# First constants waited for piece by piece, and the rows of B and C issued by SyncE between its own transfers

## The chip, the cores and the metric

The kernel runs on one Trainium2 chip, on all 8 cores. Each core works on 2 of the 16 images and needs nothing from the others. The metric is the time of the slowest core, in microseconds (us) on the device. The program is written by hand for each engine: TensorE (PE in the profile, its weight loads PEld), VectorE (DVE), ScalarE (ACT), GpSimd (POOL) and SyncE (SP), with semaphores between them.

## The reference

Input x is 16 x 128 x 64 x 64, float32. What is computed, with the weights' names left out where they are plain:

```python
h = _conv1x1(x, fc1_w, fc1_b)                      # 128 -> 256 channels
h = conv_general_dilated(h, dw_w, 'SAME', groups=256) + dw_b   # depthwise 3x3
h = _silu(h)
xz = _conv1x1(h, in_proj_w, in_proj_b)             # 256 -> 512
xi, z = split(xz, 2)
xi = _silu(xi)
y = _ss2d_core(xi, x_proj_w, dt_proj_w, dt_proj_b, A_log, Ds)
y = _ln_cf(y, out_norm_w, out_norm_b) * _silu(z)
y = _ln_cf(_conv1x1(y, out_proj_w, out_proj_b), norm_w, norm_b)
return _conv1x1(y, fc2_w, fc2_b) + x

# in _ss2d_core, for two directions over the 4096 tokens, 256 channels, 16 states:
dA = exp(dt_t[..., None] * A[None])
hs = hs * dA + (dt_t * x_t)[..., None] * B_t[:, :, None, :]
y_t = einsum('bkcn,bkn->bkc', hs, C_t)
```

## The kernel before

A core walks 32 steps (`walk`): 2 images x 2 directions x 8 windows of 512 tokens. A step has 16 states n. For each state, VectorE makes u = dtx * B for two halves of 128 channels (L1429) and runs the recurrence as a scan over 512 tokens for each half (L1436). ScalarE makes the decay exp(dt * A) (L1097). GpSimd multiplies h by C into hc (L1591), and TensorE adds hc, transposed, into `y_bank` (L624). For some states the roles are exchanged ("swapped"): GpSimd makes u (L1578, it writes a `decay` buffer) and ScalarE puts the decay into `u_bank` (L1117). VectorE's scans are the fixed beat of the program; all other work has a state in which it is written out: the next windows' convolution, projections and silus ("pre" units q of 256 tokens, named `early`, `late` and `finish` of a step), and the two norms, the gate and the last projection of finished windows (`post1`, `post2`).

**The first constants.** SyncE issues seven DMAs with one semaphore `s_first` (L489 to L490): `fc1_t`, the depthwise taps `dw_all` in three pieces (`DW_CUTS`: taps 0 to 2, 3 to 5, 6 to 8), and three tables of 74 rows for the bias and the edges (`split_rows`, `edge_scale`, `edge_f32`). VectorE waits for all seven, and then makes the convolution's weights `conv_w` = taps * fc1 piece by piece (L1379) and, after the first, the scaled bias rows (L1383). ScalarE and VectorE split the bias rows into three bf16 parts (L1000, L1387, L1003, L1389; `s_part` counts four). TensorE's first convolution takes the nine taps of half 0 as the pieces come, then a bias matmul with `split_w` (L638), then half 1. The second convolution follows, then the projections. SyncE's queue goes on with the halo rows of unit 0 (`pre_in(0)`: a row of zeros and 5 rows of x), twelve constants (`s_const`), the halo of unit 1 and the weights of the direction.

**The rows of B and C.** After a window's low-rank projection ScalarE stores B and C, 16 states x 512 tokens each, into a DRAM scratch (L1056, semaphore `s_bcst`). Then each pair of states is loaded with a broadcast over 128 partitions into one of four places of `bc_rows`: `load_bc` (L1058 to L1065), 8 loads a step, 256 in all. ScalarE issues them, at its even states n, for the pair n/2 + 2 (the next step's pairs 0 and 1 at n = 12 and 14). A load waits until GpSimd's hc has used the pair that had the place before (`s_hc`). VectorE and GpSimd wait on `s_bc` for it.

**SyncE's step** (L579 to L604) is a plain list, in this order: z and x of a finished window, the halo of the late unit, the stores of xi and z of the finishing unit, stores and next halo of the early unit, the window of xi two steps ahead, and the store of the output. Each waits for its own semaphores; what stands behind waits too.

## Time and profile before

| | us |
|---|---|
| median of 3 runs | 1839.61 |
| lowest, highest | 1835.74, 1840.36 |
| the profiled execution | 1836.69 |
| its span, slowest core (core 2) | 1834.7 |
| spans of the 8 cores | 1822.7 to 1834.7 |

The profile shows one execution, on its slowest core. The span runs from the first to the last instruction; the execution's own time has 2.0 us more around it. Busy time is that of the engine itself: waits, branches and the issuing of DMAs are not in it. "Idle before" is the engine's gap ahead of an instruction, with what ended it.

### The profile page before, as it was taken

To read this page: it belongs to the slowest core of one execution; us is meant where nothing else is said; L and a number is where in the kernel's file an instruction comes from. 1 tells how busy PE (TensorE), PEld (TensorE's weight loads), DVE (VectorE), ACT (ScalarE), POOL (GpSimd) and SP (SyncE) were. 2 spreads that over 40 slices of the span, in tenths; PEclk is the share of its full clock that TensorE was granted. 3 is DMA by queue.
4 is the path that set the end of the run, shared out by engine and by line. 5 is a ranking of instruction groups with operands and counts; after the bars stand their busy time and mean duration, and the time that the engine had idled before them with its cause. 6 is when DMAs were issued, how large, how long until landed. Compare 5 with 4: busy or idle time off the path is not lost.

```text
span 1834.7 us, 22875 instructions; the slowest of 8 cores (1822.7 to 1834.7 us)
## 1 busy us (share of the span) xinstructions
PE 1442.0 (79%) x7034; PEld 1098.3 (60%) x7034; DVE 1728.3 (94%) x1971; ACT 1350.8 (74%) x2513; POOL 1634.9 (89%) x824
## 2 busy tenths in 40 slices
PE   5999999999887877887878877776656776666677
PEld 4687777777665655665656565554444555445455
DVE  1779999999999999999998999999999999999996
ACT  2777878778668788888888777665556678788766
POOL 0378999999999999999999999999999899999995
PEclk9788878887679899998998887786566678878778
DMA  3666666677575656667556566455545455455451
GB/s 83 192 169 173 181 178 170 191 210 193 174 197 186 186 166 209 190 206 184 171 194 197 185 201 185 170 195 172 171 176 185 156 188 191 173 193 178 175 189 58
DMA packets 102381, 327.49 MB, mean 179 GB/s; under 512 B 35926, under 2 KB 53472, under 8 KB 69492
## 3 DMA queue, kind: packets, MB, share of 16 engines
q10 hardware_dynamic: 38912, 270.55, 45.9%
q1 hardware_dynamic: 63348, 55.50, 10.8%
q8 instruction: 55, 0.90, 0.2%
q14 instruction: 66, 0.54, 0.1%
HBM read 302.95 MB, written 23.07 MB: 178 GB/s over the span
## 4 chain that ended last, share of the span: by engine, by line
POOL 26%; issue 23%; DVE 20%; PE 16%; ACT 11%; DMA 2%; ACTq 1%; DVEq 0%; SPq 0%; POOLq 0%
POOL hc L1591 17%; DVE h L1436 14%; DVE u_bank L1429 5%; PE post_bank L634 5%; PE y_bank L624 5%; POOL decay L1578 4%; ACT decay L1097 3%; POOL dt L1563 2%; POOL dtx L1573 2%; ACT gated L1172 1%; PE pre_bank L668 1%; ACT u_bank L1117 1%; PE pre_bank L658 1%; PE u_bank L634 1%; DMA decay<-in_edge_rows 1%
## 5 line engine op out<-in xcount | busy, mean ns | idle before, releaser
L1591 POOL TENSOR_TENSOR hc<-h,bc_rows 128x1024 f32<-128x1024 f32 x512 | 1201.6, 2360 | 153.1 <-DVE h L1436 123.3
L1436 DVE TENSOR_TENSOR_SCAN h<-decay,carry,u_bank 128x512 f32<-128x512 f32 x726 | 888.7, 1269 | 3.1 <-ACT carry L1111 3.1
L624 PE MATMUL y_bank<-ident,hc 128*128 128x128 f32 x4096 | 675.3, 321 | 248.5 <-POOL hc L1591 215.3
L624 PEld LDWEIGHTS y_bank<-ident,hc 128*128 128x128 f32 x4096 | 570.6, 166 | 421.5 <-POOL hc L1591 305.8
L1097 ACT ACTIVATE decay<-dt,A 128x512 f32<-128x512 f32 x836 | 553.6, 715 | 111.8 <-DVE h L1436 86.3
L1429 DVE TENSOR_TENSOR u_bank<-dtx_bank,bc_rows 128x512 f32<-128x512 f32 x836 | 533.9, 687 | 1.7 <-ACT dtx_bank L1071 1.7
L1578 POOL TENSOR_TENSOR decay<-dtx,bc_rows 128x1024 f32<-128x1024 f32 x94 | 222.1, 2362 | 12.8 <-DMA bc_rows<-bc_scratch 12.5
L1436 DVE TENSOR_TENSOR_SCAN h<-u_bank,carry,decay 128x512 f32<-128x512 f32 x170 | 207.9, 1267 | 18.0 <-issue 13.3
L1117 ACT ACTIVATE u_bank<-dt,A 128x512 f32<-128x512 f32 x188 | 128.0, 687 | 87.7 <-DVE h L1436 86.8
L634 PE MATMUL post_bank<-x_halo,conv_w 128*128 128x256 f32 x504 | 141.8, 436 | 6.7 <-ACT xi L1011 5.6
L1436 DVE TENSOR_TENSOR_SCAN h<-decay,u_bank 128x512 f32<-128x512 f32 x110 | 127.9, 1207 | 13.7 <-ACT carry L1111 12.3
L634 PE MATMUL pre_bank<-x_halo,conv_w 128*128 128x256 f32 x504 | 129.3, 399 | 10.2 <-DMA x_halo<-in_x 10.2
L634 PEld LDWEIGHTS post_bank<-x_halo,conv_w 128*128 128x128 f32 x504 | 106.5, 221 | 23.7 <-issue 8.2
L634 PEld LDWEIGHTS pre_bank<-x_halo,conv_w 128*128 128x128 f32 x504 | 96.1, 202 | 24.5 <-DMA x_halo<-in_x 12.3
L658 PE MATMUL pre_bank<-xi,low_w 128*48 128x512 f32 x128 | 75.0, 717 | 32.4 <-ACT xi_out L1011 26.4
L1079 ACT ACTIVATE dt_exp<-pre_bank,dt_b 128x512 f32<-128x512 f32 x63 | 43.3, 687 | 70.5 <-PE pre_bank L668 70.1
L668 PE MATMUL pre_bank<-low_rows,dt_w 16*128 16x512 f32 x126 | 93.1, 826 | 2.5 <-ACT dt_lin L1080 2.3
L1573 POOL TENSOR_TENSOR dtx<-dt,xi 128x512 f32<-128x512 f32 x62 | 79.2, 1277 | 0.0
L1563 POOL TENSOR_TENSOR dt<-dt_exp,dt_lin 128x512 f32<-128x512 f32 x62 | 78.9, 1273 | 0.0
L721 PE MATMUL post_bank<-out_w,gated 128*128 128x256 f32 x232 | 67.8, 423 | 3.7 <-ACT o L1154 3.7
L647 PE MATMUL pre_bank<-hidden,in_w 128*128 128x256 f32 x224 | 66.5, 451 | 0.0
L1071 ACT COPY dtx_bank<-dtx 128x512 f32<-128x512 f32 x64 | 36.8, 589 | 39.6 <-DVE u_bank L1429 36.8
(184 smaller groups left out, 1481.4 us busy)
## 6 DMA issues: line engine op xcount, KB each, us to landing
bc_rows<-bc_scratch ACTq DMA_DIRECT2D x256, 1024.0 KB, 5.9
xi<-xi_scratch SPq DMA_DIRECT2D x24, 512.0 KB, 9.1
z_in<-z_scratch SPq DMA_DIRECT2D x16, 512.0 KB, 7.1
z_scratch<-z_out SPq DMA_DIRECT2D x29, 256.0 KB, 8.2
xi_scratch<-xi SPq DMA_DIRECT2D x16, 256.0 KB, 4.8
xi_scratch<-xi_out SPq DMA_DIRECT2D x16, 256.0 KB, 8.5
x_in<-in_x SPq DMA_DIRECT2D x15, 256.0 KB, 7.9
out<-result SPq DMA_DIRECT2D x15, 256.0 KB, 2.5
```

What stands on the lines that cost most here:

```text
L624: return mm(out, in_, ident[:, :], is_transpose=True, start=start, stop=True, skip_group_check=True)
L634: last = mm(out, conv_w[:, tap, a * P:(a + 1) * P], x_halo[par][:, dy:dy + ROWS, dx:dx + W], start=(tap == 0), stop=False)
L658: last = mm(pre_bank[0:LOW, :], low_w[:, c, :], xi[par][:, c, :], start=(c == 0), stop=(c == HALVES - 1))
L668: mm(pre_bank[:, :], dt_w[:, a * P:(a + 1) * P], low_rows[0:RANK, :], start=True, stop=True).then_inc(s_dtp, 1)
L1097: last = run(decay[:, n % RING, a, :], dt[s % 2][:, a, :], ACT.Exp, scale=A[:, s // WINS % DIRS, a, n:n + 1])
L1117: run(u_bank[a][:, :], dt[s % 2][:, a, :], ACT.Exp, scale=A[:, s // WINS % DIRS, a, n:n + 1]).then_inc(s_sdecay, 1)
L1429: V.tensor_tensor(u_bank[a][:, :], dtx_bank[a][:, :], bc_rows[:, n % C_RING, 0, :], ALU.mult).then_inc(done, 1)
L1436: V.tensor_tensor_scan(h[:, n % RING, a, way], rows[0], rows[1], 0.0 if st.fresh else carry[:, n, a:a + 1], ALU.mult, ALU.add).then_inc(do ...
L1563: G.tensor_tensor(dt[par][:, a, :], dt_exp[:, a, :], dt_lin[:, a, :], ALU.add).then_inc(s_dt, 1)
L1573: G.tensor_tensor(dtx[:, a, :], dt[par][:, a, :], xi[par][:, a, :], ALU.mult).then_inc(s_dtx, 1)
L1578: G.tensor_tensor(decay[:, n % RING, :, :], dtx[:, :, :], bc_rows[:, n % C_RING, 0, :].rearrange("p (a n) -> p a n", a=1).broadcast_to((P, ...
L1591: G.tensor_tensor(hc[:, n % RING, :, :], h[:, n % RING, :, :], bc_rows[:, n % C_RING, 1, :].rearrange("p (a n) -> p a n", a=1).broadcast_t ...
```

## The change

It has two parts. First, the constants: each group gets its own semaphore (`s_fc1`, `s_dw` for each piece of taps, `s_rows` for the three tables). SyncE issues `fc1_t`, the first taps, the three tables, and then the other two pieces of taps. VectorE waits for what each product reads; the wait for the tables stands between the first product and the second. TensorE takes each piece of taps for both halves of the channels, and the two bias matmuls last. The halo of unit 0 is loaded by ScalarE's queue, as its first instructions, without the row of zeros (the buffer is cleared before). On SyncE the halo of unit 1 now stands ahead of the twelve constants.

Second, the rows of B and C: `load_bc` moves to SyncE, whose step now walks the 16 states. It issues a load at each even n, and its other transfers at set states: z, x, the late halo and the finishing stores at n = 3, the window of xi at n = 9, the early unit's at n = 11, the output at n = 13. ScalarE keeps the first two loads of the program. On SyncE the stores of units 2 and 3 move into the first step.

```diff
-        s_first = sem("first_constants_loaded")
+        s_fc1 = sem("fc1_loaded")
+        s_dw = [sem(f"depthwise_taps{i}_loaded") for i in range(len(DW_CUTS))]
+        s_rows = sem("bias_rows_loaded")
...
-            for where, what in first_constants:
-                sp.dma_start(where, what).then_inc(s_first, 16)
+            sp.dma_start(fc1_t, d["fc1_t"]).then_inc(s_fc1, 16)
+            sp.dma_start(dw_all[:, DW_CUTS[0][0]:DW_CUTS[0][1], :], dw_in[:, DW_CUTS[0][0]:DW_CUTS[0][1], :]).then_inc(s_dw[0], 16)
+            for where, what in row_constants:
+                sp.dma_start(where, what).then_inc(s_rows, 16)
+            for (lo, hi), loaded in zip(DW_CUTS[1:], s_dw[1:]):
+                sp.dma_start(dw_all[:, lo:hi, :], dw_in[:, lo:hi, :]).then_inc(loaded, 16)
...
-            pre_in(0)
+            sp.wait_ge(s_cleared, 2)
+            pre_in(1)
             for where, what in constants:
                 sp.dma_start(where, what).then_inc(s_const, 16)
-            pre_in(1)
             load_directions_weights(0)
-            for q in range(AHEAD):
-                if q + 2 <= AHEAD:
-                    pre_in(q + 2)
+            for q in (0, 1):
+                pre_in(q + 2)
                 pre_out(q)
...
+            def load_bc(s1, m):
+                sp.wait_ge(s_bcst, 32 * (s1 + 1))
+                wait(sp, s_hc, s1 * STATES + 2 * m + 2 - C_RING)
+                at = 2 * (m % C_PAIRS)
+                src = bc_dram[s1 % 2:s1 % 2 + 1, 2 * m:2 * m + 2, :, :].broadcast_to((P, 2, 2, WIN))
+                sp.dma_start(bc_rows[:, at:at + 2, :, :], src).then_inc(s_bc[m % C_PAIRS], 16)
...
+                for n in range(STATES):
+                    if n % 2 == 0:
+                        m = n // 2 + 2
+                        if m < STATES // 2:
+                            load_bc(s, m)
+                        elif not st.last:
+                            load_bc(s + 1, m - STATES // 2)
+                    if n == 3 and st.post1:
+                        load_z(st.p1, st.p1 // WINS, st.p1_window)
+                    if n == 3 and st.post2:
+                        load_x(st.p2, st.p2 // WINS, WINS - 1 - st.p2 % WINS)
+                    if n == 3 and st.first:
+                        pre_in(AHEAD)
+                    if n == 9 and st.first:
+                        for q in range(2, AHEAD):
+                            pre_out(q)
+                    if n == 3 and st.late is not None:
+                        pre_in(st.late)
+                    if n == 3 and st.finish is not None:
+                        pre_out(st.finish)
+                    if n == (15 if st.first else 11) and st.early is not None:
+                        pre_out(st.early)
+                        if UNITS[s + 1][0] is not None:
+                            pre_in(UNITS[s + 1][0])
+                    if n == 9 and DIRECT <= s + 2 < IMAGES * STEPS:
+                        s2 = s + 2
+                        k2, w2 = s2 // WINS % DIRS, s2 % WINS
+                        load_window(s2, s2 // STEPS, k2, w2 if k2 == 0 else WINS - 1 - w2, b * WINS + k * (w + 1))
+                    if n == 13:
+                        if st.last:
+                            sp.dma_start(x_end, x_flat[IMAGES - 1, :, 0:WIN]).then_inc(s_x_end, 16)
+                            load_z(st.p1 + 1, IMAGES - 1, 0)
+                        if st.post2:
+                            store_out(st.p2, st.p2 // WINS, WINS - 1 - st.p2 % WINS)
+                        if st.last:
+                            load_x(st.p1, IMAGES - 1, 1)
...
-                conv(0, 0, lo, hi, u_bank[0])
+                for a in range(HALVES):
+                    for tap in range(lo, hi):
+                        dy, dx = divmod(tap, 3)
+                        mm(u_bank[0][:, a * HALF:(a + 1) * HALF], conv_w[:, tap, a * P:(a + 1) * P],
+                           x_halo[0][:, dy:dy + ROWS, dx:dx + W],
+                           start=(a == 0 and tap == 0), stop=False, skip_group_check=True)
 
             pe.wait_ge(s_part, 4)
             pe.wait_ge(s_setup_act, 1)
-            conv(0, 0, TAPS, HALVES * (TAPS + 1), u_bank[0])
+            for a in range(HALVES):
+                last = mm(u_bank[0][:, a * HALF:(a + 1) * HALF], split_w[:, a * P:(a + 1) * P], edge_bits[:, 0, :],
+                          start=False, stop=True, skip_group_check=True)
+            last.then_inc(s_conv, 1)
...
+            act.wait_ge(s_cleared, 1)
+            for lo, hi in ((1, 3), (3, ROWS + 2)):
+                nc.scalar.dma_start(x_halo[0][:, lo:hi, 1:W + 1], d["x"][0, :, lo - 1:hi - 1, :]).then_inc(s_halo[0], 16)
             nc.scalar.preload_act_table_set(LN_EXP_SET)
 
-            act.wait_ge(s_first, 16 * len(first_constants))
+            act.wait_ge(s_rows, 16 * len(row_constants))
...
-                    if n % 2 == 0:
-                        m = n // 2 + 2
-                        if m < STATES // 2:
-                            load_bc(s, par, m)
-                        elif not st.last:
-                            load_bc(s + 1, nxt, m - STATES // 2)
...
-            dve.wait_ge(s_first, 16 * len(first_constants))
-            for lo, hi in DW_CUTS:
+            dve.wait_ge(s_fc1, 16)
+            for (lo, hi), loaded in zip(DW_CUTS, s_dw):
+                dve.wait_ge(loaded, 16)
                 V.tensor_tensor(conv_w[:, lo:hi, :], dw_all[:, lo:hi, :],
                                 fc1_t.rearrange("p (t n) -> p t n", t=1).broadcast_to((P, hi - lo, INNER)),
                                 ALU.mult).then_inc(s_conv_w, 1)
                 if lo == 0:
+                    dve.wait_ge(s_rows, 16 * len(row_constants))
```

SyncE at the start of the program, before (the names are buffer<-input; `h` holds the taps, `decay` holds fc1 and two of the tables):

```order
L490 DMA decay<-in_fc_t 128x256
L490 DMA h<-in_dw_rep 128x768 x3
L490 DMA split_rows<-in_split_rows 74x512
L490 DMA decay<-in_edge_scale 74x256
L490 DMA decay<-in_edge_rows 74x768
L510 DMA x_halo<-in_zero_row 128x64 [waits halo_cleared]
L510 DMA x_halo<-in_x 128x5x64
L571 DMA in_w<-in_in_w_t 128x2x512
L571 DMA in_b<-in_in_b 128x4
```

and after:

```order
L489 DMA decay<-in_fc_t 128x256
L490 DMA h<-in_dw_rep 128x768
L492 DMA split_rows<-in_split_rows 74x512
L492 DMA decay<-in_edge_scale 74x256
L492 DMA decay<-in_edge_rows 74x768
L494 DMA h<-in_dw_rep 128x768 x2
L511 DMA x_halo<-in_x 128x2x64 [waits halo_cleared]
L511 DMA x_halo<-in_x 128x4x64
L573 DMA in_w<-in_in_w_t 128x2x512
```

The second and third piece of taps now stand behind the three tables of 74 partitions; the zero row and the 5 rows of x have gone to ScalarE, and the halo of unit 1 has come ahead of `in_w`.

TensorE at the start, the first convolution and the start of the second, before:

```order
L634 MATMUL u_bank<-x_halo,conv_w 128x256 [waits conv_weights_ready,halo0_loaded]
L634 MATMUL u_bank<-x_halo,conv_w 128x256 x2
L634 MATMUL u_bank<-x_halo,conv_w 128x256 [waits conv_weights_ready]
L634 MATMUL u_bank<-x_halo,conv_w 128x256 x2
L634 MATMUL u_bank<-x_halo,conv_w 128x256 [waits conv_weights_ready]
L634 MATMUL u_bank<-x_halo,conv_w 128x256 x2
L638 MATMUL u_bank<-edge_bits,split_w 128x256 [waits setup_scalar,split_part_ready]
L634 MATMUL u_bank<-x_halo,conv_w 128x256 x9
L638 MATMUL u_bank<-edge_bits,split_w 128x256
L634 MATMUL u_bank<-x_halo,conv_w 128x256 [waits halo1_loaded]
```

and after:

```order
L792 MATMUL u_bank<-x_halo,conv_w 128x256 [waits conv_weights_ready,halo0_loaded]
L792 MATMUL u_bank<-x_halo,conv_w 128x256 x5
L792 MATMUL u_bank<-x_halo,conv_w 128x256 [waits conv_weights_ready]
L792 MATMUL u_bank<-x_halo,conv_w 128x256 x5
L792 MATMUL u_bank<-x_halo,conv_w 128x256 [waits conv_weights_ready]
L792 MATMUL u_bank<-x_halo,conv_w 128x256 x5
L799 MATMUL u_bank<-edge_bits,split_w 128x256 [waits setup_scalar,split_part_ready]
L799 MATMUL u_bank<-edge_bits,split_w 128x256
L656 MATMUL u_bank<-x_halo,conv_w 128x256 [waits halo1_loaded]
```

Each piece's wait now covers six matmuls, three taps for each of the two halves; both bias matmuls come behind all taps.

SyncE in a step of the backward direction of the first image (z, x, halo, stores, window and output of one step), before:

```order
L547 DMA z_in<-z_scratch 128x2x512 [waits z_stored,gated_ready]
L554 DMA x_in<-in_x 128x512 [waits fc2_ready]
L510 DMA x_halo<-in_x 128x2x64 [waits conv_ready]
L510 DMA x_halo<-in_x 128x4x64
L518 DMA xi_scratch<-xi_out 256x1x256 [waits xi_ready]
L520 DMA z_scratch<-z_out 256x1x256 [waits z_ready]
L538 DMA xi<-xi_scratch 128x2x512 [waits dtx_ready,low_ranks_ready,xi_stored,skip_ready]
L560 DMA out<-result 128x512 [waits result_ready]
```

and after:

```order
L548 DMA z_in<-z_scratch 128x2x512 [waits z_stored,gated_ready]
L555 DMA x_in<-in_x 128x512
L511 DMA x_halo<-in_x 128x2x64 [waits conv_ready]
L511 DMA x_halo<-in_x 128x4x64
L519 DMA xi_scratch<-xi_out 256x1x256 [waits xi_ready]
L521 DMA z_scratch<-z_out 256x1x256 [waits z_ready]
L586 DMA bc_rows<-bc_scratch 128x2048 [waits hc_ready,b_and_c_stored] x3
L539 DMA xi<-xi_scratch 128x2x512 [waits dtx_ready,low_ranks_ready,xi_stored,skip_ready]
L586 DMA bc_rows<-bc_scratch 128x2048 [waits hc_ready,b_and_c_stored] x2
L561 DMA out<-result 128x512 [waits result_ready]
```

The loads of B and C (1024 KB each) stand between the others: the one at n = 4 directly behind z_in, x_in, the halo and two stores, the next two ahead of the window of xi and two more before the output's store.

## Rows read from the trace of the kernel before

**Rows 1.** Page, part 1: busy us of each engine, share of span, instructions.

```profile
PE 1442.0 (79%) x7034; PEld 1098.3 (60%) x7034; DVE 1728.3 (94%) x1971; ACT 1350.8 (74%) x2513; POOL 1634.9 (89%) x824
```

**Rows 2.** Windows: us, busy of each engine, granted clock, DMA share, GB/s.

```profile
core 2: us, PE busy (x) PEld busy (x) DVE busy (x) ACT busy (x) POOL busy (x), PEclk, DMA share, GB/s
0.00:57.50 57.50, 37.77 (x157) 29.68 (x158) 9.35 (x20) 17.62 (x28) 0.20 (x4) 0.99 0.45 119
57.50:118.00 60.50, 57.58 (x243) 44.95 (x242) 48.65 (x57) 48.31 (x75) 34.17 (x16) 0.78 0.57 158
118.00:1790.00 1672.00, 1312.84 (x6454) 996.94 (x6452) 1640.91 (x1846) 1256.98 (x2348) 1577.29 (x792) 0.81 0.58 184
630.00:860.00 230.00, 187.77 (x1022) 141.17 (x1022) 223.66 (x269) 197.28 (x389) 219.57 (x119) 0.95 0.63 191
```

**Rows 3.** Chain that ended last, first 60 us: start, us, what.

```profile
3.30 15.29 DMA decay<-in_edge_rows
...
18.62 0.97 DVE conv_w L1379
...
19.73 6.03 PE u_bank L634 x18
...
25.86 3.89 PE u_bank L634 x18
```

**Rows 4.** VectorE's waits: us in total, times, longest; then scans, window 57.5 to 118.

```profile
DVE h L1436 <- issue: 16.6, 17, 2.2
...
DVE h L1436 <- ACT carry L1111: 15.4, 6, 5.3
...
DVE h L1436 <- POOL decay L1578: 7.3, 9, 1.9
...
L1436 DVE TENSOR_TENSOR_SCAN h<-decay,u_bank 128x512 f32<-128x512 f32 x28 | 32.5, 1203 | 11.8 <-ACT carry L1111 10.4 <-POOL hc L1591 0.9 <-ACT decay L1097 0.6
```

**Rows 5.** The other engines' waits for B and C and for halo rows.

```profile
POOL decay L1578 <- DMA bc_rows<-bc_scratch: 12.5, 10, 2.5
...
PE pre_bank L634 <- DMA x_halo<-in_x: 10.2, 5, 3.2
```

**Rows 6.** Windows of the start, then DMA issues with KB each.

```profile
2.00:8.50 6.50, 0.00 (x0) 0.00 (x0) 0.00 (x0) 0.02 (x1) 0.00 (x0) 1.00 0.89 200
8.50:13.00 4.50, 0.00 (x0) 0.00 (x0) 0.00 (x0) 0.00 (x0) 0.00 (x0) 1.00 0.39 92
...
h<-in_dw_rep SPq DMA_DIRECT2D x3, 384.0 KB
...
decay<-in_edge_rows SPq DMA_DIRECT2D x1, 222.0 KB
```

**Rows 7.** TensorE's timeline after an idle stretch, then the window behind it.

```profile
79.11 3.65 PE L658 MATMUL pre_bank<-xi,low_w 128*48 128x512 f32 x4 [2.92 <-ACT gated L1011]
...
79.00:84.00 5.00, 4.89 (x10) 1.95 (x11) 5.00 (x7) 3.25 (x5) 0.00 (x0) 0.50 1.00 323
```

**Rows 8.** DMA issues of B and C: all; those of 738 us; ScalarE's timeline there.

```profile
bc_rows<-bc_scratch ACTq DMA_DIRECT2D x256, 1024.0 KB, 5.9
...
bc_rows<-bc_scratch ACTq DMA_DIRECT2D x1, 1024.0 KB, 9.9
...
738.17 0.39 ACTq L1065 DMA_DIRECT2D bc_rows<-bc_scratch  x1
```

**Rows 9.** SyncE's timeline, first and last of six issues; window behind them.

```profile
736.96 0.57 SPq L547 DMA_DIRECT2D z_in<-z_scratch  x1
...
743.00 1.81 SPq L538 DMA_DIRECT2D xi<-xi_scratch  x1
...
742.00:751.00 9.00, 7.96 (x48) 7.01 (x48) 7.92 (x15) 8.90 (x22) 9.00 (x5) 0.90 0.93 290
```

**Rows 10.** GpSimd's timeline: a wait for B and C, one for a variance.

```profile
693.08 2.36 POOL L1578 TENSOR_TENSOR decay<-dtx,bc_rows 128x1024 f32<-128x1024 f32 x1 [1.10 <-DMA bc_rows<-bc_scratch]
...
757.26 1.01 POOL L1545 TENSOR_TENSOR rstd<-var_eps,minus_half 128x4 f32<-128x4 f32 x1 [1.77 <-ACT var_eps L1182]
```

More of the change, by code:

```diff
@@ L459, in build @@
         dw_in = d["dw_rep"].rearrange("p (t n) -> p t n", t=TAPS)
[L460 to L462 removed]
+        row_constants = [
             (split_rows[:, :], d["split_rows"]),
```

28 lines of the change are left out of this document (removed).

## The prediction

> **What bounds the kernel now.** I read the busy totals first, then the windows, then the chain of waits at the start, and last the tables of who waited for whom. The totals [rows 1] show VectorE at 94% of a span of 1834.7 us and GpSimd at 89%; the reader should see that the missing 6% of VectorE, 106 us, is all that an edit that changes no instruction of VectorE can win. The windows [rows 2] say where those 106 us lie: 48.2 in the first 57.5 us (9.35 busy), 11.9 in the next 60.5 us (48.65 busy), 31.1 in the 1672 us from 118 to 1790 (1640.91 busy) and the rest, some 15, behind that. So the long middle is VectorE at 98% of its time, and the start is where it idles. The chain at the start [rows 3] is a DMA until 18.6 us, then products on VectorE, then convolution matmuls on TensorE without a break.
>
> The middle is not clean either. VectorE's waits [rows 4] sum up: 16.6 us with no known releaser, 15.4 us for saved carries, of which 10.4 fall in the first step (57.5 to 118 us), and 7.3 us for a u that GpSimd makes. GpSimd itself waited 12.5 us for rows of B and C, ten times, and TensorE 10.2 us for halo rows, five times [rows 5].
>
> **The change, part by part.** *The first constants.* Before, VectorE waits for all seven first DMAs, which the trace ends at 18.6 us [rows 3]. In the window from 2.0 to 8.5 us the queues move 200 GB/s, 1300 KB, which is fc1 (128 KB) and the three pieces of taps (3 x 384 KB) [rows 6]. From 8.5 to 13 us they move only 92 GB/s, and the three DMAs of 74 partitions (148 + 74 + 222 = 444 KB by their shapes) end at 18.6 us: 10.1 us for 444 KB, 44 GB/s. I read this as those three keeping to few of the 16 engines, in order, with what is queued behind them on those engines held back too. The Trainium skill, "DMA: Bandwidth & Descriptors", section "Why a DMA increments its semaphore by 16 and not by 1", says that a DMA from SyncE or ScalarE runs on the largest number of engines, up to 16, that divides its slowest dimension; for 74 that is 2. The low rate agrees with it.
>
> After the change fc1 and the first taps (512 KB) go first: at 200 GB/s from 2.0 us they are there at 4.6 us. The three DMAs of rows then take their 10.1 us, to 14.7 us. The taps' second and third pieces are behind them; one eighth of each (48 KB) shares the slow engines and costs 1.1 us at 44 GB/s, so they are complete at 15.8 and 16.9 us. VectorE makes the first product early, waits for the rows (in its program the wait for them stands ahead of the second product), and then makes the second product from 15.8 to 16.8 us (0.97 us each [rows 3]). If the pieces of taps did not share the slow engines, that product would start at 14.7 + 0.4 for the bias rows and end at 16.1 us instead, so this uncertainty is worth 0.8 us.
>
> TensorE now runs the taps of both halves piece by piece. The trace writes 36 rows for a whole convolution; 12 of them (the first taps) are done while the rows are still under way. That leaves 24 from 16.9 us. The warm price is 3.89 us for 18 rows, 0.216 each; the first 18, after an idle stretch, took 6.03 us, so 2.14 us is the price of a cold start [rows 3]. The granted clock shows the same later: after 2.92 us idle it stands at 0.50, 1.2 GHz, from 79 to 84 us [rows 7]. TensorE again idles for about 5 us before these 24, so I charge the price again: 24 x 0.216 + 2.14 + 0.2 for the last two matmuls = 7.5 us, end at 24.4 us. Before, the first convolution's second half began at 25.86 and ended, with its bias matmul, at 29.86 us. **Gain 5.4 us.** With the clock kept it is 7.5; with the rows 1.5 us later than I think it is 3.9. The casts and differences that split the bias took from 18.6 to about 25 us, 6.5 us after the rows; now they end near 21.2 us and are not the last.
>
> What could be late next: the halo of the first convolution, which ScalarE's queue now loads by itself from about 1.3 us (160 KB, away from the slow engines' backlog; before it arrived just before TensorE began); the halo of the second, now ahead of the constants and needed at 24.4 us; and the 12 constants, needed only when the second convolution has run, 2 x (3.89 + 0.11) = 8 us later, at 32.4 us. They were not late before at 37.9, and are queued behind the same DMAs as before, which are done sooner. I price all three at nothing; those 8 us of matmuls are the cover. The rest of the start is a chain of TensorE, ScalarE and VectorE, and moves up whole.
>
> *The rows of B and C.* 254 of 256 loads (1024 KB each, 5.9 us to landing in the median [rows 8]) leave ScalarE's queue for SyncE's. An issue takes some 0.4 us of ScalarE's queue [rows 8], but ScalarE is only 74% busy [rows 1] and runs an earlier activation beside it, so I give its removal nothing by itself. What changes is order. SyncE waits for the hc that frees the buffer and issues at once, where ScalarE came to the issue only behind its other work of that state. Its other transfers are spread: z, x, halo and stores at state 3, the window of xi at state 9, the output at 13. The window of xi, a load of 512 KB, stood behind the stores and now goes out at state 9. It is used in the next step, seven states later: 1672 us hold some 30 steps of 16 states, so a state is 3.4 us and the cover 24 us, more than any landing time in these rows.
>
> Around 737 us the trace shows what the burst costs: six transfers of SyncE within 6 us, and a B/C load issued among them lands after 9.9 us, not 5.9 [rows 8, 9]. Now this fourth pair stands behind z_in, x_in, the halo and two stores (512 + 256 + 192 + 256 + 256 = 1472 KB) in one queue. At the 290 GB/s of 742 to 751 us [rows 9], these and its own 1024 KB take 8.6 us from 738 us: it lands at about 747.6 with 1 us for completion, against 748.1 before. At the 200 GB/s of the start it would be 12.5 us and 3.4 us late. I take the first, since it is the rate of the same transfers. The other pairs and the halos meet less traffic and land sooner.
>
> So some of the 12.5 and 10.2 us of waits go. Worth at VectorE: at most the 7.3 us behind GpSimd's u and the 5.0 us of carries outside the first step; at least nothing. The repeated 1.0 us stalls with no known releaser are a late ScalarE and I leave them. I take 4 us, a third of 12.3, because GpSimd's waits have only short effects where it then idles anyway for a variance (1.77 us [rows 10]). **Gain 4 us, ends 0 and 12.3**, and a loss is the rival below.
>
> The last 45 us are unchanged. Sum: 5.4 + 4 = 9.4 us from the profiled execution's 1836.7 us (span 1834.7 and 2.0 around it), so 1827.3. The median of the runs shown is 1839.6, 2.9 us above that execution; from it the same sum gives **1830.2 us**.
>
> **Rivals.**
> *The middle gives nothing.* VectorE is at 98% there, and most of its stalls are ScalarE's lateness, which no queue changes. Then only 5.4 us: 1834.2. The Trainium skill, "Trainium Kernel Development and Optimization", section "Key Constraints", says that DMAs of all queues run on the same 16 engines and that issuing from several engines only saves the sequencer's issue time; by that, moving loads between queues would leave the middle as it is. The waits of rows 5 speak against this, as they come in bursts that are now spread.
>
> *Slower: one queue makes GpSimd the bound.* If the fourth pair lands 3.4 us later in the seven steps that have z, x and halo together (10 to 16 of 32), GpSimd makes its u that much later. It was busy 219.57 of 230 us there [rows 2], which leaves 2.5 us a step, and 1.1 of that is already a wait for this load [rows 10]. The wait for the variance can take up 1.8 us of delay, the other 1.6 us run into the state loop: 7 x 1.6 = 11.2 us; with a 3.9 us gain at the start and none elsewhere, 1839.6 - 3.9 + 11.2 = 1846.9. It decides from about 1.8 us of extra landing time. ScalarE's own queue gave this load a share at once, which one queue in order does not. The skill's page "DMA: Bandwidth & Descriptors", section "Queues, rings and completion order", has each engine take turns between queue rows packet by packet, which is what the load would lose.
>
> *The start gives nothing.* If the constants or the second halo, stuck behind the 74-partition DMAs, take the place of the taps, the chain after the convolutions stays. With the 4 us of the middle and 0 to 1 at the start: 1835.
>
> *More than the sum.* Clock kept (7.5) and nearly all of the movable stalls gone (9 of 12.3): 1823.
>
> **How the numbers follow.** Forecast 0.42; middle gives nothing 0.22; start gives nothing 0.11; more 0.17; slower 0.08. The range, 1822 to 1839, takes in all but the slower rival and tails of the others. About 0.3%, 5.5 us, is what a measurement of this kernel can tell from no change. The forecast (9.4 us) is over it, as is more; the empty middle stands just at it (5.4) and I split it; the empty start counts mostly as the same. Faster 0.68, same 0.24, slower 0.08.
>
> **What would show it.** In the profile after: VectorE's first product before 7 us, its second at 15 to 17.5, the first convolution over at 23 to 26 us with low clock in its second part, the first scan at 54 us instead of 59.4; constants not among the waits of TensorE. In the middle: GpSimd's wait for B and C below 6 us, TensorE's for halos below 4, VectorE's idle from 118 to 1790 at 25 to 29 us instead of 31.1, its busy time unchanged. A B/C load at state 4 of the steps with z and x that lands more than 11 us after its issue, with GpSimd waiting, would make the slower rival right; a first scan later than 56 us would fell my start.

## The result and the profile after

The changed kernel took 1829.99 us (median of 20 runs, 1823.16 to 1841.28) where the kernel before took 1835.47 us (20 runs, 1831.49 to 1840.36): ratio 0.9976, 95% interval 0.9965 to 0.9987. It is faster, by 4.4 us by the ratio, at most 6.4. The prediction named 1830.2 us, 9.4 us below a median of 1839.6 us. The median it started from was 4 us too high, so by this comparison the time was met, by luck, with about half the gain that had been worked out. A second comparison of the same two kernels (below) gave 0.9953 (0.9934 to 0.9971). The two point values are 4.4 and 8.6 us.

Read the same windows as in [rows 2] first; the slowest core is now core 4, and its profiled execution took 1827.26 us:

```profile
core 4: us, PE busy (x) PEld busy (x) DVE busy (x) ACT busy (x) POOL busy (x), PEclk, DMA share, GB/s
0.00:57.50 57.50, 44.04 (x171) 34.35 (x172) 9.62 (x20) 20.34 (x32) 0.20 (x4) 0.95 0.47 121
57.50:118.00 60.50, 55.53 (x237) 42.80 (x236) 49.53 (x59) 45.61 (x70) 35.35 (x17) 0.78 0.54 170
118.00:1790.00 1672.00, 1291.96 (x6473) 978.85 (x6471) 1648.56 (x1855) 1264.76 (x2363) 1583.71 (x795) 0.83 0.56 185
```

VectorE's busy time in the first 57.5 us went from 9.35 to 9.62 us: the state loop, which should have begun inside this window, did not. In the middle it idles 1672 - 1648.56 = 23.4 us instead of 31.1, a larger fall than forecast (25 to 29). Over all cores the same reading goes from 25.1 us in the median to 19.1.

Why the first window is no better is in the chain of waits, which answers to [rows 3] (start, us, what):

```profile
2.79 14.91 DMA h<-in_dw_rep
17.70 0.02 issue
17.73 0.97 DVE conv_w L1407
...
18.74 7.13 PE u_bank L792 x24
25.88 0.22 PE u_bank L799 x2
26.09 3.89 PE u_bank L656 x18
...
42.59 4.56 DMA bc_scratch<-low_rows
47.15 0.02 issue
47.17 10.97 DMA bc_rows<-bc_scratch
...
58.84 0.69 DVE u_bank L1458
59.53 2.24 DVE h L1465 x2
```

The first convolution ends at 26.1 us, 3.8 us earlier than on the core shown before. But the first load of B and C, issued at 47.17, takes 10.97 us to land, and the first scan starts at 59.5 us. VectorE's timeline has the products of the start (start, us, what, idle before):

```profile
6.15 0.96 DVE L1407 TENSOR_TENSOR conv_w<-h,decay 128x768 f32<-128x768 f32 x1 [4.29 <-DMA h<-in_dw_rep]
16.88 0.42 DVE L1412 TENSOR_TENSOR split_rows<-split_rows,decay 74x256 f32<-74x256 f32 x1 [9.76 <-DMA decay<-in_edge_rows]
17.73 2.01 DVE L1407 TENSOR_TENSOR conv_w<-h,decay 128x768 f32<-128x768 f32 x2 [0.43 <-DMA h<-in_dw_rep]
```

and SyncE's timeline, in the same columns, the issues behind 46 us:

```profile
47.16 0.82 SPq L586 DMA_DIRECT2D bc_rows<-bc_scratch  x2
54.42 0.97 SPq L511 DMA_DIRECT2D x_halo<-in_x  x2
```

SyncE issues the loads of pairs 2 and 3 at 47.16 us, in the same instant in which ScalarE issues pairs 0 and 1, which alone are urgent. The DMA issues of those 0.7 us show four loads of 1024 KB, two on each queue:

```profile
bc_rows<-bc_scratch SPq DMA_DIRECT2D x2, 1024.0 KB, 13.6
bc_rows<-bc_scratch ACTq DMA_DIRECT2D x2, 1024.0 KB, 13.8
```

Of the waits (total, times, longest), those that answer to [rows 4] and [rows 5]:

```profile
DVE h L1465 <- issue: 14.7, 15, 2.2
DVE h L1465 <- ACT carry L1144: 12.0, 4, 5.3
...
DVE h L1465 <- POOL decay L1607: 5.3, 6, 1.9
...
DVE u_bank L1458 <- DMA bc_rows<-bc_scratch: 4.2, 1, 4.2
...
POOL decay L1607 <- DMA bc_rows<-bc_scratch: 10.1, 7, 3.0
```

The wait of 4.2 us on VectorE is new. TensorE's wait for halo rows in the middle (10.2 us before) is gone from its list. GpSimd's wait for B and C is 10.1 us, against 12.5 on core 2 before; but that core was no typical one, since the eight cores of before wait 0.4 to 15.2 us for it, those of the changed kernel 8.6 to 12.3.

The place of [rows 9], now SyncE's timeline at 731 us:

```profile
730.77 0.57 SPq L548 DMA_DIRECT2D z_in<-z_scratch  x1
731.39 0.59 SPq L555 DMA_DIRECT2D x_in<-in_x  x1
732.03 0.94 SPq L511 DMA_DIRECT2D x_halo<-in_x  x2
733.01 0.55 SPq L519 DMA_DIRECT2D xi_scratch<-xi_out  x1
733.61 0.62 SPq L521 DMA_DIRECT2D z_scratch<-z_out  x1
734.33 8.42 SPq L586 DMA_DIRECT2D bc_rows<-bc_scratch  x3
```

and GpSimd's timeline behind it:

```profile
744.34 2.37 POOL L1607 TENSOR_TENSOR decay<-dtx,bc_rows 128x1024 f32<-128x1024 f32 x1 [1.99 <-DMA bc_rows<-bc_scratch]
```

The fourth pair leaves at 734.33 us behind 1472 KB in the same queue and lands at 744.3, after 9.9 us, with GpSimd waiting 1.99 us for it. It took 9.9 us before as well [rows 8].

**Readings used below**, each the median over the eight cores of one profiled execution, since the slowest core changes from run to run: the start of VectorE's first scan; the start of its scan number 33, with which the second of the 32 steps begins ("second step"); the time from scan 65, where the third step begins, to the end of the last scan; and of that the last eight steps. "GpSimd's wait" is its waits for B and C behind 118 us, also the median of the cores. For every kernel of this study:

```
kernel        tables  conv 1   first  second  steps   last 8   GpSimd's  ratio
              there   ends     scan   step    3 to 32 steps    wait
before         19.7    30.7    60.8   126.3   1623.0  432.0     5.8      1
after          17.0    26.2    58.4   121.3   1618.4  430.8    10.0      0.9976
after_again    17.4    27.0    58.6   121.0   1618.0  430.9     8.3      0.9953
const_only     17.2    26.7    56.4   120.4   1620.3  432.0     4.8      0.9973
loads_only     19.6    30.1    62.8   125.2   1618.6  430.9    11.4      0.9989
hold           17.3    26.7    56.4   120.4   1619.8  430.8    12.2      0.9943
spread         17.2    27.4    57.8   121.4   1619.2  431.9     1.7      0.9968
hold_five      17.3    26.6    56.2   120.1   1616.7  430.8     0.0      0.9952
halo_late      15.7    28.8    61.1   123.3   1617.8  430.8     7.0      (one run)
before_split   12.8    23.7    54.4   117.6   1621.3  431.9     7.0      0.9955
split          11.1    19.7    49.3   112.9   1621.5  430.8    15.5      0.9919
split_spread   10.3    19.2    49.8   113.1   1620.1  432.0     2.7      0.9900
split_five     10.3    18.5    49.3   112.8   1618.2  430.8     0.0      0.9899
```

"Tables there" is the start of the product that needs the three tables of 74 rows (for the kernel before and the two that load in its order, one product of VectorE later than their landing). The second step itself, between the two, took 54.7 us before and 53.0 or 53.1 in every other kernel. That 54.7 is a mixture. In the execution of before, cores 2, 3, 6 and 7 had a granted clock of 0.81 in that step and took 56.4 us for it; cores 0, 1, 4 and 5 had 0.94 to 0.97 and took 53.0. The windows of cores 0 and 2:

```profile
127.00:180.00 53.00, 45.03 (x247) 35.43 (x245) 53.00 (x59) 43.95 (x69) 49.24 (x24) 0.97 0.63 191
...
128.00:181.00 53.00, 50.71 (x247) 40.38 (x246) 49.87 (x56) 41.60 (x67) 44.81 (x22) 0.81 0.64 176
```

In the changed kernel's execution only cores 4 and 5 were at 0.81. So a difference to before in the columns "first scan" and "second step" is in part one of clocks. Over the cores at the higher clock alone, the first scan and the second step start at 60.5 and 124.2 us before, at 58.4 and 120.6 in the changed kernel, and at 56.4 and 120.4 in const_only, whose eight cores were all at the higher clock.

The ratio is that of the slowest-core times, each kernel against the kernel before beside it, and has an interval of about 0.002 on either side. The last eight steps are steadier: the eight cores of each kernel agree within 0.4 us.

### The profile page after: what moved, and what is told of

Its sections match the earlier page's. It is cut to its first block, busy times and chain, and to the rows that moved or that the text cites. A ratio compares the mean times of both kernels' runs of the same rounds, so it can differ in the third digit from the quotient of the medians.

```text
span 1825.1 us, 22876 instructions; the slowest of 8 cores (1815.3 to 1825.1 us)
## 1 busy us (share of the span) xinstructions
PE 1420.6 (78%) x7034; PEld 1078.3 (59%) x7034; DVE 1726.8 (95%) x1971; ACT 1350.2 (74%) x2513; POOL 1634.5 (90%) x824
## 4 chain that ended last, share of the span: by engine, by line
POOL 32%; issue 27%; DVE 23%; PE 9%; ACT 7%; DMA 2%; DVEq 0%; POOLq 0%; SPq 0%; ACTq 0%
POOL hc L1620 21%; DVE h L1465 16%; DVE u_bank L1458 6%; POOL decay L1607 4%; PE y_bank L646 3%; POOL dt L1592 3%; POOL dtx L1602 2%; ACT decay L1130 2%; PE post_bank L656 2%; ACT gated L1205 1%; ACT u_bank L1150 1%; PE pre_bank L690 1%; DMA h<-in_dw_rep 1%; POOL rstd L1574 1%; DMA bc_rows<-bc_scratch 1%
## 5 line engine op out<-in xcount | busy, mean ns | idle before, releaser
L646 PE MATMUL y_bank<-ident,hc 128*128 128x128 f32 x4096 | 659.5, 316 | 277.3 <-POOL hc L1620 241.8
L646 PEld LDWEIGHTS y_bank<-ident,hc 128*128 128x128 f32 x4096 | 552.5, 163 | 450.0 <-POOL hc L1620 346.7
L1607 POOL TENSOR_TENSOR decay<-dtx,bc_rows 128x1024 f32<-128x1024 f32 x94 | 222.5, 2367 | 10.1 <-DMA bc_rows<-bc_scratch 10.1
L656 PE MATMUL post_bank<-x_halo,conv_w 128*128 128x256 f32 x504 | 134.5, 418 | 14.2 <-ACT xi L1044 11.2
L656 PEld LDWEIGHTS post_bank<-x_halo,conv_w 128*128 128x128 f32 x504 | 101.9, 212 | 29.6 <-issue 15.5
L656 PEld LDWEIGHTS pre_bank<-x_halo,conv_w 128*128 128x128 f32 x504 | 96.3, 201 | 12.3
```

Of the source, the lines that this page charges most:

```text
L646: return mm(out, in_, ident[:, :], is_transpose=True, start=start, stop=True, skip_group_check=True)
L656: last = mm(out, conv_w[:, tap, a * P:(a + 1) * P], x_halo[par][:, dy:dy + ROWS, dx:dx + W], start=(tap == 0), stop=False)
L1607: G.tensor_tensor(decay[:, n % RING, :, :], dtx[:, :, :], bc_rows[:, n % C_RING, 0, :].rearrange("p (a n) -> p a n", a=1).broadcast_to((P, ...
```

## The experiments

The theory at the start: the first constants gave most of their 5.4 us, and the first loads of B and C on SyncE took part of it back; the middle gained from spreading and not from the queue. The rival: the queue matters in itself, or the start is bound by something else than the shape of its loads.

**hold.** The changed kernel, with pairs 2 and 3 of the first step held back.

```diff
+                if s1 == 0 and m == 2:
+                    sp.wait_ge(s_bc[0], 16)
+                if s1 == 0 and m == 3:
+                    sp.wait_ge(s_bc[1], 16)
```

> The changed kernel, with SyncE's first two loads of B and C (pairs 2 and 3 of the first step) each held until pair 0, then pair 1, has landed. Theory: in the changed kernel these two are issued at the same moment as ScalarE's loads of pairs 0 and 1, four loads of 1024 KB share the engines, and pair 0 lands after 11 us instead of 5.6; held back, pair 0 lands after about 5.6 us, VectorE's 4.15 us of waiting for it goes, and the first scan starts near 55.5 us on a core where it now starts at 59.4. Time about 4 us below the changed kernel, ratio to before 0.9955. Rival: the slow landing has another cause (the scratch is read too soon after its store, or ScalarE's own two loads slow each other); then pair 0 lands after 10 us again and the first scan stays at 59 us, ratio 0.9976.

Measured: 1823.21 us against 1836.06, ratio 0.9943 (0.9924 to 0.9962). The first scan moves to 56.4 us in the median, 2.0 us earlier, and VectorE's wait for B and C is gone; on the slowest core SyncE's timeline has those loads later, and the chain no longer has a load of B and C:

```profile
52.31 1.29 DVE dt L1438 x2
53.60 1.22 DVE dtx L1441 x2
54.82 0.02 issue
54.84 1.11 ACT dtx_bank L1108 x2
```
```profile
55.09 3.87 SPq L590 DMA_DIRECT2D bc_rows<-bc_scratch  x2
```

So the cause of the late first scan is shown. Its price is smaller than it looks: the second step starts at 120.4 instead of 121.3 us, so in the changed kernel 1.1 of the 2.0 us were made up within the first step. On core 0 VectorE's two waits for a saved carry in that step sum to 7.1 us in the changed kernel and 8.7 in hold: a later start meets a shorter wait. The ratio of hold is clear of the first of the changed kernel, but not of its second (0.9953), so the total does not confirm the 0.9 us.

**const_only.** The new start, with B and C on ScalarE and SyncE's transfers in the order of before.

```diff
-                for n in range(STATES):
-                    if n % 2 == 0:
-                        m = n // 2 + 2
-                        if m < STATES // 2:
-                            load_bc(s, m)
...
+                    if n % 2 == 0:
+                        m = n // 2 + 2
+                        if m < STATES // 2:
+                            load_bc(s, par, m)
```

> Only the first part of the change: constants by piece, halo 0 on ScalarE, and all loads of B and C on ScalarE as before. Theory: no early loads of pairs 2 and 3, so the whole gain of the first convolution (3.8 us in the profile) reaches the first scan, which starts near 56 us; the middle is that of before. Ratio about 0.9978, time 4 us below before. Rival: the gain of the start is lost for a reason of its own; then the first scan starts at 59 to 60 us and the ratio is 1.000.

**loads_only.** The start of before, with SyncE's new step.

```diff
+                for n in range(STATES):
+                    if n % 2 == 0:
+                        m = n // 2 + 2
+                        if m < STATES // 2:
+                            load_bc(s, m)
...
+                    if n == 3 and st.post1:
+                        load_z(st.p1, st.p1 // WINS, st.p1_window)
```

> Only the second part: loads of B and C on SyncE and its transfers by state, constants as before. Theory: pair 0 lands after about 11 us, so the first scan comes 3 to 4 us later than before (about 64 us), and the middle gains 4 to 6 us by less idle time of VectorE; together within 2 us of before, ratio 0.999 to 1.000. Rival, the middle gives nothing: 3 to 4 us slower than before, ratio 1.002.

Measured: 1831.4 us, ratio 0.9973 (0.9957 to 0.9989), and 1832.68 us, ratio 0.9989 (0.9965 to 1.0013). The halves are separate: const_only moves the second step from 126.3 to 120.4 us and leaves the last eight steps at 432.0; loads_only makes the first scan 2 us later than before (62.8), with VectorE waiting 4.6 us for B and C, but the last eight steps take 430.9 us. Their gains, 0.0027 and 0.0011, add up to 0.0038, between the two readings of the whole change (0.0024 and 0.0047); that of loads_only by itself is not clear of nothing, since its interval takes in 1.

**split.** hold, with each of the three tables loaded as 64 and 10 rows.

```diff
+        for lo, hi in ((0, 64), (64, SPLIT_ROWS)):
+            row_constants += [
+                (split_rows[lo:hi, :], d["split_rows"][lo:hi, :]),
```

> As hold, and the three tables of 74 rows are each loaded as 64 and 10 rows. Theory: 74 partitions keep to 2 of 16 DMA engines; 64 rows take 16 engines and 10 rows take 10, so all 444 KB are there about 3 us after the first taps, near 8 to 9 us instead of 16.9, the other taps by 11 us. The first convolution then waits for halo 0 (10.4 us before) or the split of the bias (6.5 us behind the tables) and ends at 17 to 20 us instead of 26.1; first scan near 48 us, ratio about 0.992. Rival: the tables are slow for their DRAM side or for their place in the queue; then they land at 15 to 17 us as before and the time is that of hold.

Measured: 1820.45 us against 1836.06, ratio 0.9919 (0.9897 to 0.9940). The tables are there at 11.1 us instead of 17.3, the first convolution ends at 19.7 instead of 26.7, the first scan starts at 49.3. What ends last at the start is now the halo (chain of the slowest core):

```profile
1.79 7.85 DMA x_halo<-in_x
9.64 0.04 issue
9.68 10.23 PE u_bank L799 x36
```

Yet steps 3 to 32 are 1.7 us longer than in hold, and GpSimd waits 15.5 us for B and C in the median, 24.0 on the slowest core. That points at SyncE's order.

**before_split.** The same edit of the tables, alone, in the kernel before.

> The kernel before with one edit: the three tables of 74 rows are loaded as 64 rows and 10 rows each, in the same place of the list. Theory (a transfer of 74 rows uses few of the 16 engines, and it alone held the start): VectorE's first product moves from 18.6 us to about 13, the first scan comes 5 to 6 us earlier in the median of the cores (60.8 to 55), the middle is unchanged, ratio 0.9965 to 0.9975. Rival (the start's loads are bound by bytes, some 1750 KB at 130 to 200 KB/us, and the shape of the tables matters little): first product at 16 us or later, first scan at 58 or later, ratio over 0.9985.

Measured: 1822.96 us against 1829.63, ratio 0.9955 (0.9936 to 0.9974). All the first loads (ten now) are there at 12.0 us instead of 18.6:

```profile
11.96 0.96 DVE L1380 TENSOR_TENSOR conv_w<-h,decay 128x768 f32<-128x768 f32 x1 [10.11 <-DMA decay<-in_edge_rows]
```

The same bytes in the same place of the queue, with a first dimension of 64 and of 10 instead of 74, gain 6.6 us there, and as much at the first scan (60.8 to 54.4). The rival by bytes is out. This single edit, of loads alone, has a ratio as good as the whole change under study (0.9976 and 0.9953). By the rule of the Trainium skill, "DMA: Bandwidth & Descriptors", section "Why a DMA increments its semaphore by 16 and not by 1" (the largest number up to 16 that divides the slowest dimension), 64 rows go to 16 engines and ten rows to 10, where 74 rows get 2. The 6.6 us agree with it in direction.

**spread.** The changed kernel, with the loads of B and C on ScalarE again and SyncE's waits for freed buffers kept, so that its own transfers stay spread by state.

```diff
-                sp.dma_start(bc_rows[:, at:at + 2, :, :], src).then_inc(s_bc[m % C_PAIRS], 16)
```

> The changed kernel, but ScalarE issues the loads of B and C again, where it did before the change; SyncE keeps its waits between its own transfers, so these stay spread by state. Theory (the spreading shortens the landings, and the queue that issues the loads is worth nothing except in the first step): ScalarE comes to pairs 2 and 3 of the first step only behind its own work, so pair 0 lands in 6 to 8 us, the first scan is at 56 to 57 us and the time is that of the kernel that holds those two loads back, ratio 0.993 to 0.996; GpSimd's wait for B and C on the slowest core stays at or under 12 us. Rival (the queue matters: an issue on ScalarE comes late and delays its activations): steps 24 to 31 take 432.0 us as before, not 430.8, VectorE idles 22 us and not 19 from the third step on, ratio 0.996 to 0.998.

**split_spread.** The same with the tables split.

> The same with the three tables of 74 rows loaded as 64 and 10 rows each. Theory (start and middle are separate and add up): first scan at 49 to 50 us in the median of the cores, ratio 0.990 to 0.993, as with the loads on SyncE. If instead the 2.6 us that steps 8 to 15 lost in the split version come from loads queued behind others on SyncE, they are gone here: steps 8 to 15 at 445 us, ratio 0.989 to 0.991.

Measured: 1824.52 us, ratio 0.9968 (0.9947 to 0.9988), and 1814.93 us, ratio 0.9900 (0.9872 to 0.9927). spread's ratio missed what was expected of it (0.993 to 0.996) and is the rival's. The stages tell the two effects apart. GpSimd's wait falls from 5.8 us before to 1.7 and 2.7 us; on the slowest core of spread:

```profile
POOL decay L1610 <- DMA bc_rows<-bc_scratch: 3.0, 4, 1.3
```

So spreading the other transfers shortens GpSimd's waits for these loads, and putting the loads behind those transfers in one queue costs more than that (10.0 us in the change). The rival was right as well: the last eight steps take 431.9 and 432.0 us, like the other three kernels with the loads on ScalarE, and 430.8 or 430.9 in every kernel with the loads on SyncE. Taking these issues away from ScalarE is worth 1.1 us in eight steps.

**split_five.** split, with z, x, the halo and the two stores at state 5 instead of 3, behind the fourth pair.

```diff
-                    if n == 3 and st.post1:
+                    if n == 5 and st.post1:
```

(and so for the other lines with n == 3 that are not the first step's)

> The version with tables in 64 and 10 rows, the first loads held back and B/C on SyncE, but z, x, the halo and the two stores go out at state 5, behind the fourth pair of B and C, not at state 3, ahead of it. Theory (the fourth pair waits in one queue behind 1472 KB): that pair lands in 5 to 7 us instead of 9.9, GpSimd's wait for B and C over the run falls by 5 us or more (it was 24 us on the slowest core of the split version), the steps 8 to 15 take 445 us instead of 447.5, ratio 0.989 to 0.992. Rival (the bytes compete wherever they stand in the queue): the fifth and sixth pairs land after 9 to 10 us in its place, GpSimd waits as long, ratio 0.991 to 0.994, or TensorE or GpSimd now wait for halo or z and it is slower.

**hold_five.** The same two edits of order, without the split.

> The changed kernel with two edits of order alone: in the first step pairs 2 and 3 of B and C wait until pairs 0 and 1 have landed, and z, x, the halo and the two stores go out at state 5 instead of 3, behind the fourth pair. The tables are as in the change. Theory (the placement at state 3 is what makes GpSimd wait, the first loads are what delays the first scan): GpSimd's wait for B and C behind 118 us goes from 10 to about 0, first scan at 56.4 us in the median; 2 to 4 us less than the changed kernel from the first loads and 0 to 2 us from the state; ratio 0.992 to 0.9955. If GpSimd's waits hold VectorE up, the steps 8 to 23 take 4 us less than with the loads merely held back (445.9 and 425.5); if they are slack, under 2 us less.

**after_again.** The changed kernel itself beside it.

> The changed kernel itself, once more, on one chip with the two kernels beside it. Ratio 0.996 to 0.9985, as before. In its profile the first pair of B and C lands about 11 us after its issue and VectorE waits some 4 us for it, first scan 58 to 60 us in the median of the cores; GpSimd waits some 10 us a core for B and C behind 118 us.

Measured: split_five 1813.98 us against 1829.63, ratio 0.9899 (0.9870 to 0.9927); hold_five 1823.20 and after_again 1823.73 us against 1833.72, ratios 0.9952 (0.9934 to 0.9971) and 0.9953 (0.9934 to 0.9971). after_again is better than was expected of it (0.996 to 0.9985). GpSimd's wait for B and C behind 118 us is 0.0 us in the median core of both fives, and at most 0.4 us on any of their 16 cores. In split_five the pair issued at 734.8 us lands in 5.3 us:

```profile
bc_rows<-bc_scratch SPq DMA_DIRECT2D x1, 1024.0 KB, 5.3
```

and what GpSimd still waits for on its slowest core is:

```profile
POOL rstd L1581 <- ACT var_eps L1222: 12.7, 6, 2.1
POOL gated L1592 <- ACT gated L1182: 2.9, 1, 2.9
POOL decay L1614 <- DMA bc_rows<-bc_scratch: 0.4, 1, 0.4
```

The wait for the variance is now 12.7 us, where the changed kernel had 4.8 and hold 4.0: much of a wait for B and C had stood in the place of this one, as the prediction supposed. Against the kernels with state 3, steps 3 to 32 are 3.1 us shorter in hold_five (1619.8 to 1616.7) and 3.3 in split_five (1621.5 to 1618.2), but hold_five has only 1.7 less than the changed kernel. In the time of the slowest core, hold_five and the changed kernel cannot be told apart, although three of its stages are shorter. split_five is the fastest version that the experiments point to, with split_spread beside it, a hundredth below the kernel before.

**halo_late.** The changed kernel, with the first halo back in SyncE's queue.

```diff
+            pre_in(0)
...
-            for lo, hi in ((1, 3), (3, ROWS + 2)):
-                nc.scalar.dma_start(x_halo[0][:, lo:hi, 1:W + 1], d["x"][0, :, lo - 1:hi - 1, :]).then_inc(s_halo[0], 16)
```

> The changed kernel, but the halo of the first convolution is loaded by SyncE behind the constants of the first convolution, as before the change, not by ScalarE beside them. If the halo on the second queue took the first constants' bandwidth (they landed 1.5 us later than at 200 KB/us), the first product is at 4.6 to 5.2 us instead of 6.2 and the tables land at 15 to 15.5 instead of 16.9. If the queue starts at a lower rate in any case, they move by under 0.5 us. TensorE's first group then waits for the halo until 17 to 19 us, so the first convolution ends 1 to 5 us later than 26.1.

Measured: one run, 1834.17 us. On the slowest core the first product starts at 5.66 us and the tables are there at 15.88:

```profile
5.66 0.96 DVE L1405 TENSOR_TENSOR conv_w<-h,decay 128x768 f32<-128x768 f32 x1 [3.81 <-DMA h<-in_dw_rep]
15.88 0.42 DVE L1410 TENSOR_TENSOR split_rows<-split_rows,decay 74x256 f32<-74x256 f32 x1 [9.27 <-DMA decay<-in_edge_rows]
16.75 2.01 DVE L1405 TENSOR_TENSOR conv_w<-h,decay 128x768 f32<-128x768 f32 x2 [0.44 <-DMA h<-in_dw_rep]
```

In the medians the first product moves by 0.3 us (6.2 to 5.9), the tables by 1.3 (17.0 to 15.7), against 1.7 with the repeated changed kernel. So, by one execution of halo_late, 160 KB of halo on the second queue delay the tables by some 1.5 us and the first taps hardly. The halo itself is then there at 18.6 us (core 5) and holds TensorE, so the change's placement is still the better one, by 1.8 to 2.6 us at the end of the first convolution. The first taps' lateness against the forecast is therefore not the halo. Nor is it a low rate: in halo_late the queues of core 5 moved some 516 KB from 1 to 4 us (27, 212 and 277), about fc1 and the first taps, and the first product began 1.7 us later:

```profile
2.00:3.00 1.00, 0.00 (x0) 0.00 (x0) 0.00 (x0) 0.03 (x1) 0.00 (x0) 1.00 0.88 212
3.00:4.00 1.00, 0.00 (x0) 0.00 (x0) 0.00 (x0) 0.00 (x0) 0.00 (x0) 1.00 0.79 277
```

What fills these 1.7 us stays open.

## Why the prediction came out as it did

**First constants, 5.4 us.** Right in kind, mis-sized: about 4 us. With the constants alone (const_only) the first convolution ends 4.0 us earlier in the median, the first scan starts 4.4 us earlier (4.1 against the cores of before at the higher clock), and on cores at the higher clock the second step 3.8 us earlier (124.2 to 120.4; with all of the change 120.6, so 3.6). The medians over all cores give 5.9 and 5.0 at the second step and would seem to confirm the forecast, but the rest of that goes with the low clock of four cores of before. Inside the sum the terms were too early. The first taps were there at 6.2 us, not 4.6 (the test of the first product, before 7, held). The tables were there at 17.0 where 4.6 + 10.1 = 14.7 was forecast. Some 1.3 us of these 2.3 (1.7 by the repeated run) is the first halo beside them, which the text priced at nothing as "away from the slow engines' backlog"; the other 1.0 us, by halo_late's 15.7, goes with the first taps' lateness. The taps' second piece stood 0.8 us behind the tables (1.1 forecast), so the second product began at 17.7, against 15.8. TensorE's 24 rows took 7.13 us for 7.3, with the clock low in their first half as the forecast had it, which these windows show (the granted clock is the third number from the end):

```profile
18.70:22.20 3.50, 3.46 (x8) 2.84 (x9) 2.68 (x4) 1.23 (x2) 0.00 (x0) 0.51 0.59 138
22.20:26.00 3.80, 3.80 (x20) 3.22 (x20) 0.69 (x3) 2.15 (x3) 0.00 (x0) 1.00 0.10 16
```

At 0.51 of full speed, 1.2 GHz, eight matmuls fill 3.5 us; at 2.4 GHz twenty fill 3.8. The convolution ended at 26.1, outside 23 to 26 by a hair, 3.8 us earlier than before instead of 5.4.

**"The rest of the start is a chain ... and moves up whole": this step failed.** By the prediction's own test (first scan at 54, and over 56 fells the start) it fell: 58.4 us. The chain has a DMA in it, the load of the first pair of B and C, and the change gave that load company. The order of the edit was looked at for the middle and not at the first step, where ScalarE used to issue pairs 2 and 3 only 7.5 and 12.4 us behind pair 0 (core 2 of before), because its own work stood ahead. SyncE has no such work and issues them at once. hold shows cause and cure. At the second step the loss was only 0.9 us, and 0.2 to 0.6 us on cores at the higher clock (120.6, and 121.0 in after_again, against 120.4), so what the start lacked there is almost all the size of the first term and not this step.

**The middle, 4 us.** Near in size, wrong in its parts. From the third step on, the three kernels without SyncE's new step took 1623.0, 1621.3 and 1620.3 us; the five with it, the tables whole and the burst at state 3, took 1618.4, 1618.0, 1618.6, 1617.8 and (hold) 1619.8: 3.0 us less in the mean. Each is one profiled execution, and pairs of them differ: loads_only against before gives 4.4 us, the changed kernel against const_only 1.9, hold against const_only 0.5. But "its removal gives nothing by itself" missed: the issues off ScalarE give 1.1 us in the last eight steps alone. And the other part, fewer waits of GpSimd for B and C ("below 6 us"), did not come: 10.0 us in the median core, where it was 5.8. The 12.5 us that the forecast wanted to shorten was the reading of one core. TensorE's waits for halos went, as forecast.

**The slower rival** had the mechanism right: the fourth pair behind 1472 KB in one queue lands late and GpSimd waits for it. The price was too high. It landed after 9.9 us, as it did before the change, and not 3.4 us later (the forecast had 9.6 us, of which 1 us for completion stood on no row). The whole wait was worth at most 1.5 to 3 us at VectorE, by hold_five against the changed kernel and against hold. *The middle gives nothing* is refuted, by the last eight steps alone. By the rule of the Trainium skill that it leaned on ("Trainium Kernel Development and Optimization", section "Key Constraints") what a queue move saves is the issuing engine's time. The 1.1 us, which spread shows, are that saving. *The start gives nothing* is refuted by const_only.

**What the total cannot tell.** The stages of the two profiled executions add up to 5.0 + 1.7 + 4.6 us on the median core (start, second step, the rest), more than twice what the first comparison of slowest cores gave, 4.4 us; the second gave 8.6. The 1.7 us of the second step go with the clock of four cores in that one execution of before. On cores at the higher clock the same three stages give 3.6 + 0 + 4.6 us. The span of the middle core, which was taken in every execution of the later comparisons, agrees: against the kernel before beside it, it is 4.0 us shorter in const_only, 3.6 in loads_only, 7.9 in hold and 8.9 in after_again (drawing the executions anew gives intervals of 1 to 3 us on either side). So a core gains some 8 or 9 us, near the 9.4 of the forecast, of which the constants gave less and the loads as much as was worked out. For the slowest core, which is the metric, whether the gain is nearer to 4 or to 9 us stays open.

## What to carry to other kernels

A load's first dimension belongs in the list of what is looked at first: three tables of 74 rows, 444 KB, were what VectorE waited for after the 1280 KB ahead of them, and cutting them in 64 and 10 was worth as much as the reordering of all of this kernel's transfers. When issues move to an emptier queue, look for the places where the old engine's lateness was a useful delay: the first use of a ring, when all its buffers are free at once. And behind a move of loads into a shared queue, place the bulky transfers right behind the load that the next engine needs, not ahead of it: GpSimd's wait went, though the time of hold_five does not show it. A stage that is compared between two executions wants the granted clock of its cores beside it.

## What was not expected of the hardware

Moving an issue of 0.39 us [rows 8] off ScalarE shortened the last eight steps by 1.1 us, and not by a core's luck: the 64 cores' readings with the loads on SyncE reach from 430.8 to 431.2, the 40 with them on ScalarE from 431.9 to 432.2. The place can be found. Put beside the changed kernel instruction by instruction, on core 0, spread differs in five of the eight steps, and in each at a single scan, one of a swapped state that reads a decay which ScalarE puts into `u_bank`: it begins 0.2 us later, behind an idle gap of 0.11 us. ScalarE starts that decay 32.04 us into the step in the changed kernel and 32.36 in spread, where it has the issues in its queue. A second queue's 160 KB delayed tables in the first queue by some 1.5 us while they moved the first product by 0.3 (one execution without them). And a step of the start can be 3.4 us longer on cores whose TensorE was granted less: of the 104 readings of the second step, the ten at a clock of 0.81 took 56.4 us, the other 94, at 0.89 to 0.97, took 53.0 to 53.6. In the changed kernel's execution core 0 has VectorE busy 53.00 of 53.00 us in the second step at a clock of 0.97, core 4 only 48.79 at 0.81 (windows of both cores):

```profile
122.00:175.00 53.00, 44.94 (x252) 35.97 (x252) 53.00 (x59) 43.95 (x71) 49.24 (x24) 0.97 0.56 188
...
122.00:175.00 53.00, 50.89 (x246) 40.87 (x245) 48.79 (x54) 44.30 (x71) 44.04 (x22) 0.81 0.48 163
```
